# Layer-norm statistics of an audio tower, moved from VectorE to ScalarE accumulators

### Which function is being tuned?

```python
out = jnp.einsum('bnf,fd->bnd', stats, s_proj_w) + s_proj_b
out = (out - mu) * jax.lax.rsqrt(var + LN_EPS) * ln_g + ln_b          # 0
h = out + pos_emb
a = _layernorm(h)                                                     # 1
out = (q * states + aug).reshape(b, s, h * d) @ Wo + bo
h = h + (out - mean) * jax.lax.rsqrt(var + LN_EPS) * ln_scale + ln_bias   # 2
z = _layernorm(h)                                                     # 3
h = h + ffn(z)
```

### What was edited?

The matrices that feed normalisations 0 and 2 (`sproj` with its bias, `wo` with its bias) are centred once in the head, so that the projected rows have mean zero: ScalarE sums their columns with an accumulator, GpSimd makes the means, ScalarE subtracts them. `bn_stats` and `bn_aggr` go. The variance comes from a Square with an accumulator on ScalarE, and for 1 and 3 the mean comes from an accumulator on the VectorE instruction that makes `h1` or `h2`.

```diff
+            def mean_of(i, tile):
+                done(pool, "h1ed" if i == 1 else "h2ed", tile)
+                pool.tensor_tensor(mean_part[i][:], row_sum[i][:], const[:, C_PART:C_PART + 1], ALU.mult).then_inc(S[f"ms{i}"], 1)
+                pool.tensor_tensor(neg_mean[i][:], row_sum[i][:], mean_block[:, 0:1], ALU.mult).then_inc(S[f"nm{i}"], 1)
...
+            def square_token(tile):
+                done(act, "sprojed", tile)
+                done(act, "rstd0", tile, 1)
+                act.activation(squared[0][:], token_p[:, 0:D], ACT.Square, scale=1.0 / 16, accum_out=var[0][:, 0:1]).then_inc(S["sq0ed"], 1)
...
+            def square_h(i, src, tile):
+                done(act, f"ms{i}", tile)
+                act.activation(squared[i][:], src, ACT.Square, scale=1.0 / 16, bias=mean_part[i][:, 0:1], accum_out=var[i][:, 0:1]).then_inc(S[f"sq{i}ed"], 1)
...
+            def centre_sproj():
+                act.activation(sproj_b, sproj_b, ACT.Identity, bias=w_means[:, 6:7])
+                for c in range(6):
+                    last = act.activation(sproj[:, c, :], sproj[:, c, :], ACT.Identity, bias=w_means[:, c:c + 1])
+                last.then_inc(sproj_steps, 1)
...
-                dve.bn_stats(bn[i][:], src).then_inc(S[f"bn{i}"], 1)
-                dve.bn_aggr(mv[i][:], bn[i][:]).then_inc(S[f"mv{i}"], 1)
...
-                dve.scalar_tensor_tensor(out=h0[:], in0=token_p[:, 0:D], scalar=mv[0][:, 0:1], in1=ln_g, op0=ALU.subtract, op1=ALU.mult).then_inc(S["h0ced"], 1)
+                dve.tensor_tensor(h0[:], token_p[:, 0:D], ln_g, ALU.mult).then_inc(S["h0ced"], 1)
...
-                dve.scalar_tensor_tensor(out=h1[p][:], in0=h0[:], scalar=rstd[0][:, 0:1], in1=pos_b[:], op0=ALU.mult, op1=ALU.add).then_inc(S["h1ed"], 1)
-                norm_stats(1, h1[p][:], tile, "h1ed")
+                dve.scalar_tensor_tensor(out=h1[p][:], in0=h0[:], scalar=rstd[0][:, 0:1], in1=pos_b[:], op0=ALU.mult, op1=ALU.add,
+                                         accum_out=row_sum[1][:, 0:1]).then_inc(S["h1ed"], 1)
```

The same holds for 2 (`attention_scale`, `square_out`) and 3 (`residual`, `square_h2`). The lists of stages are ordered anew on every engine. VectorE's period before and after:

```diff
             def period(at):
-                dots(at(1), 0)
-                odd_state(at(5))
-                dots(at(1), 1)
                 query_state(at(5))
                 silu_a(at(6))
+                dots(at(1), 1)
                 silu_b(at(6))
                 dots(at(1), 2)
-                token(at(3))
+                invert_sum(at(2))
                 dots(at(1), 3)
-                norm_mean(0, at(3))
-                attention_out(at(5))
-                invert_sum(at(2))
-                attention_mean(at(5))
+                token_scale(at(3))
+                attention_scale(at(5))
+                token_out(at(3))
+                residual(at(5))
+                key_query(at(4))
+                logit_max(at(1))
+                scores(at(4))
+                maxima8(at(1))
+                variance(at(2))
                 result(at(6))
...
+                dots(at(0), 0)
                 even_state(at(4))
+                maxima1(at(1))
+                odd_state(at(4))
```

More of the change, by code:

```diff
@@ L145, in audio_tower @@
         expo = [sb(f"expo{i}", P, BLOCK) for i in range(2)]
-        expo_sum, inv_sum = sb("expo_sum", P, 1), sb("inv_sum", P, 1)
+        expo_sum = sb("expo_sum", P, 1)
+        inv_sum = [sb(f"inv_sum{i}", P, 1) for i in range(2)]
         weight = sb("weight", P, ST * JR)
@@ L154, in audio_tower @@
         h0 = sb("h0", P, D)
-        bn = [sb(f"bn{i}", P, 6) for i in range(4)]
-        mv = [sb(f"mv{i}", P, 2) for i in range(4)]
+        squared = [sb(f"squared{i}", P, D) for i in range(4)]
+        var = [sb(f"var{i}", P, 1) for i in range(4)]
+        row_sum = [sb(f"row_sum{i}", P, 1) for i in range(4)]
+        mean_part = [sb(f"mean_part{i}", P, 1) for i in range(4)]
+        w_rows, w_means = sb("w_rows", P, 7), sb("w_means", P, 7)
+        wo_rows, wo_means, bo_sum, bo_mean = sb("wo_rows", P, NC), sb("wo_means", P, NC), sb("bo_sum", P, 1), sb("bo_mean", P, 1)
         neg_mean = [sb(f"neg_mean{i}", P, 1) for i in range(4)]
@@ L263, in periods @@
         def periods(eng, period):
-            with eng.Fori(LAGS // 2, TILES // 2) as h:
+            with eng.Fori(LAGS // 2, TILES // 2 - 1) as h:
                 for c in range(2):
@@ L307, in load_token_rows @@
                 done(sp, "maxed8", tile, 2)
+                if isinstance(t, int):
+                    done(sp, "dot3", tile, 2)
                 sp.dma_start(xt[p][:], x[:, bass.ds(2 * t * BLOCK, 2 * BLOCK), :].rearrange("b r d -> b (r d)")).then_inc(xt_in[p], 16)
@@ L446, in _ @@
                     at = lambda lag: tile_of(h, c - lag)
+                    load_token_rows(at(0))
+                    load_block_rows(at(1))
+                    place_weights(at(1))
+                    load_pos(at(0))
                     store(at(6))
[L448 to L458, removed]
+            load_block_rows(at_tile(21))
+            load_token_rows(at_tile(22))
+            place_weights(at_tile(21))
+            load_last_token_rows(at_tile(23))
+            load_pos(at_tile(22))
+            store(at_tile(16))
+            load_pos(at_tile(23))
+            load_block_rows(at_tile(22))
+            store(at_tile(17))
+            place_weights(at_tile(22))
+            load_experts()
+            store(at_tile(18))
+            load_last_block_rows(at_tile(23))
+            load_first8()
             place_weights(at_tile(23))
-            load_pos(at_tile(23))
-            store(at_tile(18))
-            load_experts()
             store(at_tile(19))
@@ L594, in _ @@
             rstd_of(2, at_tile(0))
+            add_pos(at_tile(2))
+            spread_weights(at_tile(3))
+            carry_state(at_tile(1))
+            mean_of(3, at_tile(0))
             rstd_of(0, at_tile(2))
-            rstd_of(3, at_tile(0))
-            add_pos(at_tile(2))
-            rstd_of(1, at_tile(2))
+            offset_of(3, at_tile(0))
+            mean_of(1, at_tile(2))
+            offset_of(1, at_tile(2))
+            add_pos(at_tile(3))
+            residual_bias(at_tile(1))
@@ new lines, in _ @@
+            periods(pool, period)
+            spread_weights(at_tile(20))
+            carry_state(at_tile(18))
+            add_aug(at_tile(17))
+            rstd_of(0, at_tile(19))
+            rstd_of(2, at_tile(17))
+            mean_of(1, at_tile(19))
+            mean_of(3, at_tile(17))
+            offset_of(1, at_tile(19))
+            offset_of(3, at_tile(17))
+            add_pos(at_tile(20))
+            decay_state(at_tile(18))
+            spread_weights(at_tile(21))
+            add_aug(at_tile(18))
@@ L613, in _ @@
+            residual_bias(at_tile(18))
+            rstd_of(0, at_tile(20))
+            mean_of(1, at_tile(20))
+            rstd_of(2, at_tile(18))
+            offset_of(1, at_tile(20))
+            mean_of(3, at_tile(18))
+            offset_of(3, at_tile(18))
+            add_pos(at_tile(21))
+            carry_state(at_tile(19))
             decay_state(at_tile(19))
-            add_pos(at_tile(21))
+            residual_bias(at_tile(19))
+            add_aug(at_tile(19))
+            rstd_of(2, at_tile(19))
@@ L615, in _ @@
+            rstd_of(0, at_tile(21))
             spread_weights(at_tile(22))
[L616 to L621, removed]
+            mean_of(3, at_tile(19))
+            mean_of(1, at_tile(21))
+            offset_of(3, at_tile(19))
+            offset_of(1, at_tile(21))
+            add_pos(at_tile(22))
             carry_state(at_tile(20))
-            add_pos(at_tile(22))
@@ L672, in mean_and_square @@
                 done(act, "rdenned", tile)
-                act.activation(mean_var[:, 0, :], sums[:, 0:D], ACT.Identity, scale=inv_sum[:, 0:1])
-                act.activation(mean_sq[:], sums[:, 0:D], ACT.Square, scale=inv_sum[:, 0:1]).then_inc(S["msqed"], 1)
+                act.activation(mean_var[:, 0, :], sums[:, 0:D], ACT.Identity, scale=inv_sum[tile[1]][:, 0:1])
+                act.activation(mean_sq[:], sums[:, 0:D], ACT.Square, scale=inv_sum[tile[1]][:, 0:1]).then_inc(S["msqed"], 1)
             def evacuate_maxima(tile):
@@ new lines, in centre_sproj, with sums_of_wo @@
+            def centre_sproj():
+                act.wait_ge(sproj_steps, 2)
+                act.wait_ge(sproj_steps, 1)
+                act.activation(sproj_b, sproj_b, ACT.Identity, bias=w_means[:, 6:7])
+                for c in range(6):
+                    last = act.activation(sproj[:, c, :], sproj[:, c, :], ACT.Identity, bias=w_means[:, c:c + 1])
+                last.then_inc(sproj_steps, 1)
+            def sums_of_wo():
+                act.wait_ge(mats_in, 16)
+                for c in range(NC):
+                    last = act.activation(wo[:, c, :], wo[:, c, :], ACT.Copy, scale=0.5, accum_out=wo_rows[:, c:c + 1])
+                last.then_inc(wo_steps, 1)
@@ new lines, in centre_wo, with sum_of_bo, centre_bo @@
+            def centre_wo():
+                act.wait_ge(wo_steps, 2)
```

(191 more changed lines are left out.)

577 lines of the change are left out of this document (280 added, 297 removed).

### What does the profiler show before the change?

The page is one execution under the profiler, slowest core; times in us unless marked ns, Lnnn a source line. Parts: engine busy times, 40 slices in busy tenths (PEclk is TensorE's granted clock), DMA queues, the critical chain, the costliest instruction groups (busy, mean ns, idle before and its releaser), DMA issues.

```text
span 600.2 us, 10025 instructions
## 1 busy us (share of the span) xinstructions
PE 517.7 (86%) x2542; PEld 293.4 (49%) x2542; DVE 525.6 (88%) x1611; ACT 352.3 (59%) x710; POOL 274.8 (46%) x470
## 2 busy tenths in 40 slices
PE   0396977998899899989988998999899899987797
PEld 0133444556545654655565456546554645552453
DVE  5869997999999999999999999999999999975552
ACT  0226769667766676666676666766676574532131
POOL 0303245555545544654555555545544665541131
PEclk9999899999999999999999999999999999999599
DMA  8998998477766966796578668766966704000200
GB/s 328 319 323 282 301 264 242 170 183 246 240 210 167 276 219 192 185 287 202 181 222 260 200 160 272 235 194 175 286 215 181 202 2 167 10 9 15 79 0 1
DMA packets 39780, 115.57 MB, mean 193 GB/s; under 512 B 16833, under 2 KB 23313, under 8 KB 36369
## 3 DMA queue, kind: packets, MB, share of 16 engines
q1 hardware_dynamic: 39618, 115.23, 63.6%
q10 hardware_dynamic: 144, 0.13, 0.2%
HBM read 111.93 MB, written 3.09 MB: 192 GB/s over the span
## 4 chain that ended last, share of the span: by engine, by line
DVE 43%; issue 14%; PE 12%; DMA 10%; POOL 10%; ACT 7%; SPq 3%; DVEq 1%; ACTq 0%; POOLq 0%
DVE product L1293 16%; DMA xt<-in_x 5%; DVE bn L1331 5%; POOL offset L491 5%; DMA xx<-in_x 5%; POOL rstd L487 3%; DVE late L1395 2%; ACT L739 2%; DVE kb L1359 2%; PE psum L1082 2%; DVE mv L1336 2%; DVE max L1304 2%; PE psum L1091 1%; PE psum L1114 1%; DVE h L1352 1%
## 5 line engine op out<-in xcount | busy, mean ns | idle before, releaser
L1293 DVE CUSTOM_DVE_ANT_0 product<-xt,psum,wproj_row 128x256 f32<-128x256 f32 x384 | 161.4, 476 | 3.2 <-DMA xt<-in_x 1.4
L975 PE MATMUL psum<-mats,aT 128*128 128x512 f32 x288 | 141.2, 613 | 8.3 <-ACT aT L722 5.6
L664 ACT ACTIVATE xx<-xx 128x4096 f32<-128x4096 f32 x24 | 86.8, 3618 | 31.2 <-DMA xx<-in_x 31.2
L933 PE MATMUL psum<-xx,spread 128*32 128x512 f32 x768 | 87.4, 595 | 0.4 <-issue 0.4
L975 PEld LDWEIGHTS psum<-mats,aT 128*128 128x128 f32 x288 | 51.3, 191 | 70.1 <-issue 58.5
L958 PE MATMUL psum<-mats,stats 128*128 128x256 f32 x288 | 66.3, 380 | 0.8 <-DMA mats<-in_mats 0.6
L958 PEld LDWEIGHTS psum<-mats,stats 128*128 128x128 f32 x288 | 54.5, 190 | 10.0 <-ACT stats L691 1.1
L487 POOL TENSOR_TENSOR rstd<-ve,const 128x1 f32<-128x1 f32 x96 | 53.0, 552 | 7.5
L1304 DVE TENSOR_TENSOR max<-xt 128x2048 f32<-128x2048 f32 x24 | 55.7, 2319 | 0.0
L484 POOL TENSOR_TENSOR neg_mean<-mv,const 128x1 f32<-128x1 f32 x48 | 11.4, 238 | 89.9 <-DVE mv L1336 89.9
L933 PEld LDWEIGHTS psum<-xx,spread 128*32 128x32 f32 x768 | 22.7, 109 | 60.5 <-issue 60.5
(11 more groups left out here) (163 smaller groups left out, 1038.7 us busy)
## 6 DMA issues: line engine op xcount, KB each, us to landing
xx<-in_x SPq DMA_DIRECT2D x92, 512.0 KB, 9.6
xt<-in_x SPq DMA_DIRECT2D x22, 2048.0 KB, 7.9
pos<-in_L_tok_pos_emb SPq DMA_DIRECT2D x24, 128.0 KB, 8.2
tower_out<-h SPq DMA_DIRECT2D x23, 128.0 KB, 2.2
mats<-in_mats SPq DMA_DIRECT2D x1, 2828.0 KB, 17.5
xt<-in_x SPq DMA_DIRECT2D x4, 512.0 KB, 7.1
xt<-in_experts SPq DMA_DIRECT2D x1, 2048.0 KB, 9.6
weight<-expo SPq DMA_DIRECT2D x96, 2.0 KB, 6.4
```

The lines of the kernel that those rows point to most:

```text
L664: act.activation(xx[p][:, 1, :], xx[p][:, 0, :], ACT.Square).then_inc(S["squared"], 1)
L933: last = pe.matmul(bank[0][s * BL:(s + 1) * BL, :], spread[:, s, j, :], xx[p][:, :, col:col + D], start=(j == 0), stop=(j == JR - 1), tile ...
L975: last = pe.matmul(to, aT[:, c, :], w[:, c, :], start=(c == 0), stop=(c == 1))
L1293: last = dve.tensor_tensor_reduce(out=product[:, j, :], in0=xt[p][:, c * D:(c + 1) * D], in1=wproj_p[:, 0:D], scale=1.0, scalar=wproj_b, o ...
```

### What were the times without the change?

| what | us |
|---|---|
| time, median of 3 runs | 602.8 (602.44 to 603.43) |
| the profiled execution's own time | 602.21 |
| its span in the profile | 600.2 |
| VectorE busy in the span | 525.6 (88%) |
| TensorE busy in the span | 517.7 (86%) |
| ScalarE busy in the span | 352.3 (59%) |
| GpSimd busy in the span | 274.8 (46%) |
| VectorE busy, 0 to 40 us | 25.71 |
| VectorE busy, 540 to 570 us | 15.60 |

### What was predicted before the run?

VectorE was taken to bound the loop, then TensorE after the change: 22 us from eighteen steady tiles plus 7 us from head and drain, 29 us together, bring 602.8 to 574 us, 8 times in 10 between 561 and 588 us.

### Did it help?

New time over old: 0.9702, so faster.

The changed kernel takes 585.0 us (median of 4, 584.07 to 585.84) against 602.89 us: a ratio of 0.9702, 95% interval 0.9685 to 0.9719. The profiled execution has a span of 581.9 us against 600.2.

The account below looks back on a forecast made before the run.

Parts of the forecast that it names:

- VectorE's statistics were what the loop waited for: Steady loop: VectorE bounds the kernel at 20.54 us a tile; removing its statistics instructions frees 2.35 us of each period.
- that the bound passes to TensorE, with 19.0 us of work and some waits: Steady loop: TensorE's work stays the same, 19.0 us a period, and becomes the bound, plus waits its order keeps.
- the period of 19.3 us: Steady loop: time per tile after the change, TensorE's 19.0 us plus some waits, a gain of 1.2 us a period.
- VectorE's own work, put at 18.1 us a period: Steady loop: VectorE's floor without the 2.35 us of statistics, with two accumulator reads at 0.1 us each added.
- ScalarE's squares fit in: Steady loop: four squares at 0.65 us each, 2.6 us in all, bring ScalarE from 13.9 to 16.5 us, under the bound.
- head and drain, -7 us: Six tiles outside steady state lose 14 us of VectorE work; half is counted, 7 us, as other things also bind.
- the loop, -22 us for 18 periods: Steady loop: eighteen tiles in steady state, each 1.2 us shorter, give 22 us.
- The rival that the statistics' round trip would close a cycle beyond the period: Loop: VectorE, GpSimd, ScalarE, GpSimd round trip makes the period 20.9 us, the kernel about 611 us; chance of slower 0.07.

### Why the time fell into the range and the new bound was wrong

The prediction was 574 us in a range of 561 to 588 us; 585.0 us came, a gain of 17.9 us where 29 were forecast.

- **Right: VectorE's statistics were what the loop waited for.** This is the main cause of the gain. With `bn_stats` and `bn_aggr` alone put back on VectorE in the changed kernel, their results unread, it took 616.1 us instead of 585.0. With them alone taken out of the kernel before, in its old order, it took 577.2 us instead of 602.9. 16.7 of the 18.3 us that the span lost lie in 15 periods of the loop, which went from 20.54 to 19.43 us.
- **Wrong: that the bound passes to TensorE, with 19.0 us of work and some waits.** With 0.86 us more TensorE work a tile, doubled passes of a matmul (`ffn_up3`) ahead of a wait, the kernel took 582.8 us: no loss. With the same 0.86 us in another matmul (`ffn_down`), between the attention's output projection (`project_out`) and the value projection, it took 600.6 us: all of it, every period. Both kernels give TensorE the same total, so that total doesn't set the period. A round of one period does: 8.40 us from VectorE's `u`, the weighted value rows, through maxima, state and GpSimd's `add_aug` to the start of `project_out`, and 11.00 us of TensorE from there to the value that the next `u` waits for. It has no slack: `project_out` starts 0.06 us after `add_aug` ends, and VectorE waits 0.8 us a period ahead of `u`. With the 0.86 us put into it the second part became 11.86 us and the first stayed 8.40.
- **Near by luck: the period of 19.3 us, measured 19.43.** It was TensorE's 19.0 us and 0.3 us of waits, which no row gave. TensorE was busy 18.6 us a period in the changed kernel, and the period comes from the round, which the prediction did not have. TensorE stands close behind it, though: with one GpSimd operation moved away from the maxima, the period fell by no more than 0.26 us, because in every second tile TensorE's own queue then came later than GpSimd, by 0.48 us.
- **Mis-sized: VectorE's own work, put at 18.1 us a period.** It is 18.6 us (20.97 us a period with the statistics put back, less their 2.35 us). What was missing is contention: the new lists of stages set two GpSimd operations on 128x256 beside VectorE's last two maxima, which went from 692 to 1059 ns and from 425 to 780 ns, 0.72 us together. With one of the GpSimd operations moved away, one maximum went to 470 ns and the kernel to 580.3 us.
- **Right: ScalarE's squares fit in.** They are 366 to 502 ns with 187 to 199 ns for the accumulator, about what was forecast. Cut to one column they change nothing: 584.2 us.
- **Mis-sized: head and drain, -7 us, and the loop, -22 us for 18 periods.** Only 15 periods ran steadily in the changed kernel, and they gave 1.11 us each instead of 1.2. The rest gave 1.6 us, where the forecast had 7 us and three more periods: start -3.65, the last six tiles -1.47, the end +3.53 us. The last six tiles took 109.1 us with the newly written drain, and 105.8 us in the old order without statistics. The length of the squares is little of that difference, since with squares of one column they took 108.5 us; the rest was not isolated. Of the 3.53 us lost at the end 1.67 us are the last 16 matmuls, which took 5.28 us instead of 3.61 over a stretch where TensorE's granted clock was 0.57 on the mean (see the last section); the rest is not explained.
- **The rival that the statistics' round trip would close a cycle beyond the period** did not come, though a cycle did become the bound, another one, at 19.4 us. Wrong on the way was also a first reading of the changed trace, that the binding round spans two periods: added work would then have cost half, and it cost 0.05 us at one place and all of itself at the other.

Left open: the 8 us between 577.2 us (old order without statistics) and 585.0 us. By place, in the profiled executions, the start of the changed kernel is 3.5 us shorter, its 15 periods are 3.3 us, its last six tiles 3.4 us and its end 3.5 us longer. The loss in the periods goes with the contention: with the one GpSimd operation moved away they took 287.5 us, against 288.1 us in the old order without statistics. Why the last tiles and the end are longer is not shown.

### What carries over to other kernels?

When the fullest engine is relieved, the next bound need not be the next fullest engine: follow the wait that the relieved engine now has, back around until it returns to itself, and add up that round. In this kernel the same work cost next to nothing ahead of a wait that could hold it and its whole length inside the round, so test a bound by adding work at two places, not one. After a reordering, compare the mean length of each instruction with the old one: where one became longer without a change of shape, look which engine now runs beside it.

### What did the runs show of the hardware?

- **VectorE and GpSimd held each other up, in turns.** A GpSimd product on 128x1, 0.19 us when alone, took 2.05 us: begun at 303.70 us, 0.27 us after VectorE's 128x2048 maximum, it ended at 305.75, just after that maximum's end at 305.71. GpSimd's `decayed` went from a mean of 739 to 1538 ns and `pos_b` from 728 to 1115 ns once they stood beside the maxima; `pos_b` moved beside `u` and a dot product, which read one operand from PSUM, took 737 ns. In the timeline of the changed kernel the two engines take turns: `decayed`, begun during the 128x1024 maximum, ended 0.59 us after that maximum; the 128x512 maximum ended 0.55 us after `decayed`, `pos_b` 0.58 us after the 128x512 maximum, and the 128x256 maximum 0.28 us after `pos_b`. Each of these is 0.14 to 0.15 us less than the instruction's length in the kernel before (739, 692, 728 and 425 ns). The Trainium skill, page "SBUF — State Buffer", section "Who interferes with whom", says that a VectorE instruction with two SBUF inputs contends with a GpSimd instruction that reads SBUF, that the port pair they share is an exclusive lock, and that issue order decides who blocks. The trace agrees: the product's end follows the maximum's end by 0.04 us, and in the loop each instruction ends as if it had started 0.15 us before the end of the other engine's.
- **The end of the kernel ran at half of TensorE's clock for a different time in each kernel.** In all these kernels TensorE idles some 5 us while VectorE ranks the experts (5.28 us in the changed kernel), and in that time the granted clock falls to 0.50, that is from 2.4 to 1.2 GHz. Busy times by stretch (PE, PEld, DVE, ACT, POOL, clock, DMA share, GB/s) of the kernel before, where it stayed low for some 14 us:

```profile
552.00:571.00 19.00, 11.52 (x38) 6.39 (x39) 11.08 (x42) 1.85 (x5) 2.64 (x7) 0.64 0.23 67
```

of the changed kernel, with its last matmuls:

```profile
530.00:551.00 21.00, 12.80 (x41) 7.00 (x41) 12.11 (x47) 2.41 (x6) 2.62 (x7) 0.59 0.05 10
...
574.00:578.00 4.00, 3.61 (x10) 1.20 (x11) 0.00 (x0) 0.23 (x1) 0.00 (x0) 0.57 0.00 0
...
574.39 5.28 PE L1517 MATMUL psum<-xx 128*8 128x256 f32 x16 [0.41 <-ACT xx L1128]
```

and of the same order with doubled `ffn_up3` passes:

```profile
536.00:542.00 6.00, 3.21 (x9) 2.67 (x10) 5.38 (x21) 0.00 (x0) 1.14 (x4) 0.50 0.12 17
542.00:574.00 32.00, 28.72 (x180) 15.24 (x179) 14.90 (x53) 9.87 (x26) 9.60 (x24) 1.00 0.01 3
...
573.99 3.61 PE L1518 MATMUL psum<-xx 128*8 128x256 f32 x16 [0.41 <-ACT xx L1128]
```

With the doubled `ffn_up3` passes the clock is back at 542 us, some 6 us after the fall. In the changed kernel it stays low for 17 of the 21 us and falls once more at 574 us, where the last 16 matmuls take 5.28 us instead of 3.61. From `key_query` of the last tile to the end it is 73.8 us against 70.0 us, although TensorE has more to do with the doubled passes. These are single profiled executions, and it is not shown that the added passes brought the clock back: with doubled `ffn_down` passes it stayed low for nearly 21 us (mean clock 0.53 from 549 to 571 us).
